# A causal mask moved from a TensorE matmul into VectorE's row-maximum pass, with the output projection split by head and a new slot order

## The chip, the core and the metric

The kernel runs on one core of one Trainium2 chip. TensorE (PE) multiplies matrices and writes its results to PSUM; VectorE (DVE), ScalarE (ACT) and GpSimd (POOL) do the elementwise work; SyncE (SP) issues the DMAs. Each engine works through its own instructions in order, and engines wait for each other on semaphores. The metric is the time of one execution on the device in microseconds (us); lower is better.

## The reference, cut to what matters

One transformer block with adaptive layer norms, 8 sequences of 1024 tokens, width 512, 4 heads of 128, a feed-forward part of width 2048:

```
mod = (silu(c) @ Wmod) -> sa, ca, ga, sb, cb, gb
h = layernorm(x) * (1 + ca) + sa
q, k, v = h @ wq, h @ wk, h @ wv      # per head; rotary embedding on half of q and k
s = q @ k.T / 128;  s = s - 1e30 * (i < j)          # causal mask
p = softmax(s);  o = p @ v
x = x + ga * (concat(o) @ wo)
h = layernorm(x) * (1 + cb) + sb
x = x + gb * (relu(h @ W1 + b1) @ W2 + b2)
```

All of it is float32. The kernel splits each float32 operand into a high and a low part and multiplies with three matmuls (the helper `three`, lines 324 to 326).

## The kernel before, in words

The program has four stages on TensorE: projections of 16 chunks of 512 tokens (up to about 600 us), attention over 32 heads (8 sequences of 4; about 600 to 1390 us), the first feed-forward product with the second layer norm of the next sequence beside it, and the second feed-forward product. The order on every engine is written out by hand; there is no scheduler.

**Slots.** Attention goes by slots, 12 to a head (`SLOTS`). For head g, the scores of row tile i (128 queries against (i+1)*128 keys, `scores`) stand in slot 12g + `SCORE_SLOT[i]`. For them DVE takes the negated row maximum (`maxima`, line 1291), ACT the exponential with a row sum (`exps`, line 981, into the tile `probs`), DVE the reciprocal of the sum (`inverse`, line 1298), and POOL multiplies the row by it (`normalise`, line 1579; of tile 7 DVE does half, line 1302). The probabilities are then turned on PE in 12 chunks (`turn_probs`, line 765): chunks 0 to 3 hold 4, 3, 2, 1 blocks of 128 for the first 512 queries (group 0), chunks 4 to 7 hold 4 blocks each and chunks 8 to 11 hold 4, 3, 2, 1 for the last 512 (group 1). ACT copies a turned chunk to its high part (`turned_high`, line 990), DVE takes the low part (`turned_low`, line 1308), and PE multiplies it with v (`attend`, lines 324 to 326, tile names pT and v). Chunk c is attended in slot c + `LAG`, and chunk c + 1 is turned at the start of that slot. There are two buffers for turned chunks and two for scores. After a group's last chunk ACT and DVE move its sum to `oT_hi` and `oT_lo` (lines 1005 and 1318).

**PE's order in a slot** is: turn chunk c + 1, the scores of the slot if it has any (`filler`), a whole unit of the output projection if the slot has one, attend chunk c. **DVE's** is (`slot_work`): low part of chunk c + 1, maximum of the slot's scores, reciprocal of the slot before, residual of the slot's unit (line 1326), low part of a finished group, and in slot 10 the low part of the next v.

**Mask.** Where a row tile ends, one more matmul (line 748, bfloat16, `ident16` by `mask16`) adds -1e30 above the diagonal to the last 128 columns in PSUM.

**Output projection.** A unit is 128 output columns of 512 tokens: 4 heads by 3 matmuls (`output`), accumulated in one of the two banks `o_ps` that `attend` also uses. The 8 units of a sequence are placed in the slots of the next sequence's heads by `OUTPUT_AT`, those of sequence 6 by `OUTPUT_EARLY` in heads 28 to 30, four of the last sequence by `OUTPUT_LAST` behind head 31, and four behind the last slot. Heads 0 to 3 have no units beside them.

**Behind the last head** the second layer norm of sequence 0 (`sums`, `centre2`, squares, two DMA round trips, `scale2`) must be done before the first feed-forward matmul. Its work on DVE begins in head 31.

## Time and profile before

| | us |
|---|---|
| median of 3 runs | 2764.92 (2763.28 to 2769.22) |
| the profiled execution | 2763.94, of which its span 2762.1 |
| PE busy | 2655.1 (96% of the span) |
| DVE busy | 1643.9 (60%) |
| POOL, ACT busy | 1261.9, 1244.3 |

The span goes from the first instruction to the last one's end. PE's busy share is high in every stage, so what counts is PE's own work and the short waits between. Matmuls overlap in the records: one of 512 columns is shown as 0.39 us, but the next starts 0.23 us after it. So what a matmul costs is read from one start to the next.

### The profile page before, as it was taken

Reading aid. Unit: us, or ns where it says so; the run is one execution under the profiler, and the core shown is the slowest. Engines: PE = TensorE matmul, PEld = TensorE weight load, DVE = VectorE, ACT = ScalarE, POOL = GpSimd, SP = SyncE. Lnnn points to the kernel's source line nnn. Section 1 sums busy time; section 2 is a strip of 40 time slices with the busy share of each in tenths; the row PEclk is TensorE's granted clock in tenths of the full one; section 3 lists DMA queues with packets and bytes.
Section 4 is the critical chain, followed back from the end, with each engine's and each line's share of the span. In section 5 each row is a group of like instructions: output and inputs, shape, how many; then the busy total and the mean of one; then the engine's idle time right before and its main releaser. Section 6 shows DMA issues by size and latency. Waiting matters only on the chain.

```text
span 2762.1 us, 34751 instructions
## 1 busy us (share of the span) xinstructions
PE 2655.1 (96%) x12680; PEld 2177.0 (79%) x12680; DVE 1643.9 (60%) x2556; ACT 1244.3 (45%) x2251; POOL 1261.9 (46%) x801
## 2 busy tenths in 40 slices
PE   3999999999999999999889999999999899999999
PEld 1787888877888888888777888888887688888887
DVE  4454554447776767776855454454443866777776
ACT  2333333347666666665634333333333544444443
POOL 2333344459677777776556454555444310110110
PEclk7999999999999999999999999999999999999999
DMA  5887888742333333333255455555565587777775
GB/s 177 221 196 144 188 178 188 159 148 78 111 108 103 115 115 99 104 107 122 73 183 198 176 202 210 198 183 179 214 235 211 193 285 249 235 253 249 254 254 172
DMA packets 260970, 488.10 MB, mean 177 GB/s; under 512 B 45744, under 2 KB 82864, under 8 KB 260800
## 3 DMA queue, kind: packets, MB, share of 16 engines
q1 hardware_dynamic: 260800, 485.89, 56.8%
q8 instruction: 100, 1.64, 0.3%
q14 instruction: 70, 0.57, 0.1%
HBM read 284.35 MB, written 201.46 MB: 176 GB/s over the span
## 4 chain that ended last, share of the span: by engine, by line
PE 86%; DVE 6%; POOL 3%; DMA 2%; issue 1%; ACT 1%; SPq 1%; DVEq 0%; ACTq 0%; POOLq 0%
PE banks L324 27%; PE banks L326 27%; PE banks L325 27%; PE banks L765 4%; DVE neg_max L1291 1%; POOL probs L1579 1%; DVE pT_lo L1308 1%; PE banks L748 1%; PE banks L684 1%; DMA ln_stats<-mean_rstd 1%; POOL w_s L1637 0%; POOL w L1637 0%; DVE oT_lo L1318 0%; DMA operand<-a_operands 0%; DVE x_out L1445 0%
## 5 line engine op out<-in xcount | busy, mean ns | idle before, releaser
L1579 POOL TENSOR_SCALAR probs<-probs,inv_sum 128x512 f32<-128x512 f32 (+6 forms) x256 | 427.2, 1680 | 106.1 <-DVE inv_sum L1298 105.5
L1098 ACT ACTIVATE operand_hi<-operand 128x512 fp32r<-128x512 f32 x448 | 281.3, 634 | 324.1 <-PE banks L326 273.1
L1423 DVE TENSOR_TENSOR operand_lo<-operand,operand_hi 128x512 fp32r<-128x512 f32 x448 | 328.5, 754 | 163.0 <-ACT operand_hi L1098 160.1
L324 PE MATMUL banks<-h2T_hi,w_hi 128*128 128x512 f32 x1024 | 400.1, 391 | 5.9 <-POOL w_lo L1596 4.1
L326 PE MATMUL banks<-h2T_hi,w_lo 128*128 128x512 f32 x1024 | 400.1, 391 | 0.0
L325 PE MATMUL banks<-h2T_lo,w_hi 128*128 128x512 f32 x1024 | 400.0, 391 | 0.0
L324 PE MATMUL banks<-operand_hi,w_combo_hi 128*128 128x512 f32 x896 | 351.3, 392 | 14.6 <-DVE operand_lo L1423 14.2
L325 PE MATMUL banks<-operand_lo,w_combo_hi 128*128 128x512 f32 x896 | 349.6, 390 | 0.0
L326 PE MATMUL banks<-operand_hi,w_combo_lo 128*128 128x512 f32 x896 | 349.6, 390 | 0.0
L1075 ACT ACTIVATE a_stage<-banks,b_columns 128x512 f32<-128x512 f32 x256 | 173.3, 683 | 266.6 <-PE banks L326 250.9
L990 ACT ACTIVATE pT_hi<-banks 128x512 fp32r<-128x512 f32 (+3 forms) x384 | 187.8, 490 | 229.4 <-PE banks L765 229.1
L1308 DVE TENSOR_TENSOR pT_lo<-banks,pT_hi 128x512 fp32r<-128x512 f32 (+3 forms) x384 | 212.6, 554 | 105.3 <-ACT pT_hi L990 104.9
L1644 POOL TENSOR_SCALAR x_out<-x_out,mod_columns 128x1024 f32<-128x1024 f32 x32 | 59.8, 1890 | 444.7 <-DMA x_out<-x1T 444.6
L324 PE MATMUL banks<-hT_hi,wqk_hi 128*128 128x512 f32 x512 | 201.5, 394 | 32.1 <-DVE hT_lo L1262 32.1
L324 PEld LDWEIGHTS banks<-h2T_hi,w_hi 128*128 128x128 f32 x1024 | 192.9, 188 | 48.4 <-POOL w_lo L1596 4.6
L325 PEld LDWEIGHTS banks<-h2T_lo,w_hi 128*128 128x128 f32 x1024 | 192.9, 188 | 41.0
L326 PEld LDWEIGHTS banks<-h2T_hi,w_lo 128*128 128x128 f32 x1024 | 192.9, 188 | 40.4
L324 PEld LDWEIGHTS banks<-operand_hi,w_combo_hi 128*128 128x128 f32 x896 | 168.8, 188 | 56.0 <-DVE operand_lo L1423 16.6
L1291 DVE TENSOR_REDUCE neg_max<-banks 128x1 f32<-128x128 f32 (+7 forms) x256 | 192.5, 752 | 29.1 <-PE banks L748 23.5
L325 PE MATMUL banks<-hT_lo,wqk_hi 128*128 128x512 f32 x512 | 200.2, 391 | 0.0
L326 PE MATMUL banks<-hT_hi,wqk_lo 128*128 128x512 f32 x512 | 200.2, 391 | 0.0
L1630 POOL TENSOR_TENSOR a_stage<-a_stage 128x512 f32<-128x512 f32 x64 | 108.5, 1695 | 200.3 <-ACT a_stage L1075 192.0
(145 smaller groups left out, 5653.2 us busy)
## 6 DMA issues: line engine op xcount, KB each, us to landing
operand<-a_operands SPq DMA_DIRECT2D x224, 512.0 KB, 4.9
a_operands<-a_stage SPq DMA_DIRECT2D x64, 1024.0 KB, 4.4
a_operands<-a_stage SPq DMA_DIRECT2D x64, 768.0 KB, 3.6
qk_rows<-qk_stage SPq DMA_DIRECT2D x128, 256.0 KB, 4.1
xn<-in_x SPq DMA_DIRECT2D x16, 1024.0 KB, 6.2
xt<-in_xT SPq DMA_DIRECT2D x16, 1024.0 KB, 8.3
v_rows<-v_stage SPq DMA_DIRECT2D x64, 256.0 KB, 3.9
x_res<-in_xT SPq DMA_DIRECT2D x64, 256.0 KB, 3.0
```

Source lines behind the costliest of these rows:

```text
L324: pe.matmul(out, a_hi, b_hi, start=start, stop=False)
L325: pe.matmul(out, a_hi, b_lo, start=False, stop=False)
L326: return pe.matmul(out, a_lo, b_hi, start=False, stop=stop)
L765: ins = pe.transpose(pT_ps[c % 2][:, o:o + P], probs[:, col:col + P], ident[:])
L990: act.activation(pT_hi[:, c % 2, c0:], pT_ps[c % 2][:, c0:], ACT.Copy).then_inc(pT_hi_done, 1)
L1075: act.activation(a_stage[:, n % 2, tile, :], a_ps[(4 * n + q) % 4], ACT.Relu, bias=b1_cols[:, block:block + 1]).then_inc(relu_done, 1)
L1098: act.activation(op_hi[step % RINGS][:], operand[:, r % 4, step % 2, :], ACT.Copy).then_inc(op_hi_done, 1)
L1291: dve.tensor_reduce(neg_max[:, g % 2, i:i + 1], s_ps[n % 2][:, 0:(i + 1) * P], AX.X, ALU.max, negate=True).then_inc(max_done, 1)
L1308: dve.tensor_tensor(pT_lo[:, c % 2, c0:], pT_ps[c % 2][:, c0:], pT_hi[:, c % 2, c0:].bitcast(F32), ALU.subtract).then_inc(pT_lo_done, 1)
L1423: dve.tensor_tensor(op_lo[step % RINGS][:], operand[:, step // 2 % 4, step % 2, :], op_hi[step % RINGS][:].bitcast(F32), ALU.subtract).the ...
L1579: pool.tensor_scalar(p, p, inv_sum[:, g % 2, i:i + 1], None, ALU.mult).then_inc(norm_done, 1)
L1630: pool.tensor_tensor(x[:, 5, :], x[:, 2, :], x[:, 4, :], ALU.subtract).then_inc(t2_done, 1)
```

## The change

Three things. (1) The mask matmul goes. `mask` becomes a tile of 1024 columns, zero but for its last 128, which hold the triangle. `maxima` becomes one `tensor_tensor_reduce` that reads the scores and the right end of the mask, writes -(scores + mask) back in place and gives its minimum, the negated maximum, as accumulator; `exps` then takes the exponential with scale -1. (2) A unit of the output projection is issued in parts of one head (3 matmuls), two parts to a slot: of the first unit of a head the parts stand in slots 5 and 8 (bank 1), of the second in slots 11 and 0 of the next (bank 0). All heads from 4 to 31 have two units. (3) The scores move to new slots, `LAG` is 10, and the splitting of q, k and v moves with them; the loads on SP follow. Some tiles change places, and the first load of the layer norm's group waits for the scores of head 30.

```diff
-Q_SPLIT, K_SPLIT, V_SPLIT = 1, 4, 10
-SCORE_SLOT = [-2, -1, 1, 2, 4, 5, 7, 8]
-LAG = 9
+Q_SPLIT, K_SPLIT, V_SPLIT, V_LOW = 0, 5, 3, 5
+SCORE_SLOT = [-1, 0, 1, 3, 4, 6, 7, 9]
+LAG = 10
...
-OUTPUT_AT = [(0, 3), (0, 6), (1, 0), (1, 3), (2, 0), (2, 3), (3, 0), (3, 3)]
-OUTPUT_EARLY = [(0, 2), (0, 4), (0, 6), (1, 0), (1, 2), (1, 4), (1, 6), (2, 0)]
-OUTPUT_LAST = [(0, 2), (0, 4), (0, 6), (0, 8)]
+FIRST_PARTS = {5: [0, 1], 8: [2, 3]}
+SECOND_PARTS = {11: [0, 1], 0: [2, 3]}
+LAST_AT = [3, 5, 7, 9]
...
             def scores(g, i):
-                        ins = pe.matmul(s_ps[n % 2][:, i * P:end], ident16[:], mask16[:], start=False, stop=True)
...
             for slot in range(8, LAST_SLOT + 1):
                 c = slot - LAG
...
-                filler(slot)
+                if slot % SLOTS == 0:
+                    parts(slot)
+                row(slot)
+                if slot % SLOTS > 0:
+                    parts(slot)
                 if c >= 0:
                     attend(c)
...
             def output(u, h, bank_, groups, units):
+                if h == 0:
+                    pe.wait_ge(oT_lo_done, max(2 * (H * b + H - 1) + c + 1, groups))
+                    if units > 0:
+                        pe.wait_ge(x1_done, units)
...
             def exps(g, i):
-                               bias=neg_max[:, par, i:i + 1], accum_out=row_sum[:, par, i:i + 1]).then_inc(exp_done, 1)
+                               bias=neg_max[:, par, i:i + 1], scale=-1.0, accum_out=row_sum[:, par, i:i + 1]).then_inc(exp_done, 1)
...
             def maxima(g, i):
-                dve.tensor_reduce(neg_max[:, g % 2, i:i + 1], s_ps[n % 2][:, 0:(i + 1) * P], AX.X, ALU.max,
-                                  negate=True).then_inc(max_done, 1)
+                s = s_ps[n % 2][:, 0:(i + 1) * P]
+                dve.tensor_tensor_reduce(out=s, in0=s, in1=mask[:, (NT - 1 - i) * P:], scale=-1.0, scalar=-3.0 * MASKED, op0=ALU.add,
+                                         op1=ALU.min, accum_out=neg_max[:, g % 2, i:i + 1]).then_inc(max_done, 1)
...
             def slot_work(slot):
+                unit = finished_at(slot)
+                if unit and unit[1] == 0:
+                    residual(*unit)
                 found = scores_at(slot)
                 if found:
                     maxima(*found)
...
-                if at == V_SPLIT and 0 <= g < HEADS - 1:
-                    v_low(g + 1)
+                if 0 < g < HEADS and at == V_LOW:
+                    v_low(g)
...
             def load_group(f):
+                if f < 2:
+                    sp.wait_ge(scores_done, NT * (HEADS - 1))
...
-                if slot == LAST_SLOT - 30:
+                if slot == LAST_SLOT - 22:
                     load_group(0)
                     load_group(1)
```

PE before, where head 13 ends its scores and head 14 (k_98, q_96) begins: turned chunks are L765, the mask L748, v_101 is head 13's v.

```order
L326 MATMUL banks<-pT_hi,v_101 128x512
L765 MATMUL banks<-ident,probs 128x128 x2
L324 MATMUL banks<-k_98,q_96 128x128
L325 MATMUL banks<-k_98,q_96 128x128
L326 MATMUL banks<-k_98,q_96 128x128
L748 MATMUL banks<-mask_51,ident_50 128x128
L324 MATMUL banks<-pT_hi,v_101 128x384
L325 MATMUL banks<-pT_lo,v_101 128x384
L326 MATMUL banks<-pT_hi,v_101 128x384
L765 MATMUL banks<-ident,probs 128x128
```

The same place after (v_100 is head 13's v, turned chunks are L774):

```order
L337 MATMUL banks<-pT_hi,v_100 128x512
L774 MATMUL banks<-ident,probs 128x128 x2
L335 MATMUL banks<-k_97,q_95 128x128
L336 MATMUL banks<-k_97,q_95 128x128
L337 MATMUL banks<-k_97,q_95 128x128
L335 MATMUL banks<-oT_hi,wo_hi 128x512
L336 MATMUL banks<-oT_lo,wo_hi 128x512
L337 MATMUL banks<-oT_hi,wo_lo 128x512
L335 MATMUL banks<-oT_hi,wo_hi 128x512
L336 MATMUL banks<-oT_lo,wo_hi 128x512
L337 MATMUL banks<-oT_hi,wo_lo 128x512
L335 MATMUL banks<-pT_hi,v_100 128x384
```

The mask is gone, and two parts of a unit (six matmuls with oT) stand between the first scores of the next head and chunk 1.

DVE before, from the last maximum of head 13 to the half row that DVE normalises (L1302):

```order
L1308 TENSOR_TENSOR pT_lo<-banks,pT_hi 128x512
L1291 TENSOR_REDUCE neg_max<-banks 128x1
L1298 RECIPROCAL inv_sum<-row_sum 128x1
L1318 TENSOR_TENSOR oT_lo<-banks,oT_hi 128x512
L1308 TENSOR_TENSOR pT_lo<-banks,pT_hi 128x384
L1298 RECIPROCAL inv_sum<-row_sum 128x1
L1302 TENSOR_SCALAR probs<-probs,inv_sum 128x512
L1308 TENSOR_TENSOR pT_lo<-banks,pT_hi 128x256
```

The same place after:

```order
L1327 TENSOR_TENSOR pT_lo<-banks,pT_hi 128x512
L1310 ISA banks,neg_max<-banks,mask 128x1024
L1310 ISA neg_max 128x1
L1337 TENSOR_TENSOR oT_lo<-banks,oT_hi 128x512
L1327 TENSOR_TENSOR pT_lo<-banks,pT_hi 128x384
L1317 RECIPROCAL inv_sum<-row_sum 128x1
L1321 TENSOR_SCALAR probs<-probs,inv_sum 128x512
L1327 TENSOR_TENSOR pT_lo<-banks,pT_hi 128x256
```

Each maximum is now two instructions, the pass and one that writes its accumulator, and the low part of the finished group (oT_lo) stands right behind the widest of them.

## Rows read from the trace of the kernel before

**Rows 1.** The page, part 1: busy time, share and instructions of each engine
```profile
PE 2655.1 (96%) x12680; PEld 2177.0 (79%) x12680; DVE 1643.9 (60%) x2556; ACT 1244.3 (45%) x2251; POOL 1261.9 (46%) x801
```

**Rows 2.** Busy time in one stretch (PE, PEld, DVE, ACT, POOL), PE's clock, DMA share, GB/s
```profile
671.00:1258.00 587.00, 572.54 (x3360) 478.77 (x3358) 412.25 (x815) 367.18 (x790) 434.19 (x241) 1.00 0.34 108
```

**Rows 3.** Waits of PE from 671 to 1258 us: total us, times, longest
```profile
PE banks L324 <- DVE pT_lo L1308: 14.9, 30, 0.5
```

**Rows 4.** Timeline of DVE, line 1302, one in each head: start and duration, us
```profile
610.56 0.49 DVE L1302 TENSOR_SCALAR probs<-probs,inv_sum 128x512 f32<-128x512 f32 x1
...
670.87 0.49 DVE L1302 TENSOR_SCALAR probs<-probs,inv_sum 128x512 f32<-128x512 f32 x1
...
940.40 0.49 DVE L1302 TENSOR_SCALAR probs<-probs,inv_sum 128x512 f32<-128x512 f32 x1
...
964.71 0.48 DVE L1302 TENSOR_SCALAR probs<-probs,inv_sum 128x512 f32<-128x512 f32 x1
...
989.78 0.48 DVE L1302 TENSOR_SCALAR probs<-probs,inv_sum 128x512 f32<-128x512 f32 x1
...
1258.71 0.48 DVE L1302 TENSOR_SCALAR probs<-probs,inv_sum 128x512 f32<-128x512 f32 x1
...
1362.65 0.49 DVE L1302 TENSOR_SCALAR probs<-probs,inv_sum 128x512 f32<-128x512 f32 x1
```

**Rows 5.** Timeline of PE around one mask matmul
```profile
905.62 0.27 PE L326 MATMUL banks<-k,q 128*128 128x128 f32 x1
905.74 0.23 PE L748 MATMUL banks<-mask,ident 128*128 128x128 bf16 x1
905.77 0.47 PE L324 MATMUL banks<-pT_hi,v 128*128 128x512 f32 x1
906.09 0.39 PE L325 MATMUL banks<-pT_lo,v 128*128 128x512 f32 x1
906.32 0.39 PE L326 MATMUL banks<-pT_hi,v 128*128 128x512 f32 x1
```

**Rows 6.** Timelines of PE, ACT and DVE where a head's last scores end
```profile
935.61 0.60 PE L765 MATMUL banks<-ident,probs 128*128 128x128 f32 x4
...
936.25 0.60 ACT L990 ACTIVATE pT_hi<-banks 128x512 fp32r<-128x512 f32 x1 [1.35 <-PE banks L765]
...
936.88 0.69 DVE L1308 TENSOR_TENSOR pT_lo<-banks,pT_hi 128x512 fp32r<-128x512 f32 x1 [0.39 <-ACT pT_hi L990]
...
937.20 0.40 PE L326 MATMUL banks<-k,q 128*128 128x512 f32 x1
...
937.70 1.23 DVE L1291 TENSOR_REDUCE neg_max<-banks 128x1 f32<-128x1024 f32 x1
938.84 0.15 DVE L1298 RECIPROCAL inv_sum<-row_sum 128x1 f32<-128x1 f32 x1
938.91 0.67 DVE L1318 TENSOR_TENSOR oT_lo<-banks,oT_hi 128x512 fp32r<-128x512 f32 x1
...
940.10 0.44 PE L324 MATMUL banks<-pT_hi,v 128*128 128x384 f32 x1 [0.49 <-DVE pT_lo L1308]
```

**Rows 7.** Groups of instructions by line and form: count, busy us, mean ns, idle before
```profile
L1291 DVE TENSOR_REDUCE neg_max<-banks 128x1 f32<-128x1024 f32 x24 | 29.4, 1225 | 3.3
L1308 DVE TENSOR_TENSOR pT_lo<-banks,pT_hi 128x512 fp32r<-128x512 f32 x144 | 98.9, 687 | 58.4 <-ACT pT_hi L990 58.4
L1326 DVE SCALAR_TENSOR_TENSOR x_res<-banks,mod_columns,x_res 128x512 f32<-128x512 f32 x48 | 36.0, 751 | 60.3 <-PE banks L326 60.3
...
L1445 DVE SCALAR_TENSOR_TENSOR x_out<-u_sum,mod_columns,x_out 128x512 f32<-128x512 f32 x64 | 46.1, 771 | 5.9 <-POOL x_out L1644 3.5 <-ACT u_sum L1089 2.4
...
L981 ACT ACTIVATION_READ_ACCUMULATOR probs<-banks,neg_max 128x1 f32 x256 | 50.7, 198 | 0.0
```

**Rows 8.** Timeline of PE, first feed-forward matmul; line 473, landing of the group loads
```profile
1412.16 0.80 PE L324 MATMUL banks<-h2T_hi,w_hi 128*128 128x512 f32 x1 [4.15 <-POOL w_lo L1596]
...
DMA to landing us min/median/max: 5.8/8.3/11.3
```

110 lines of the change are left out of this document (56 added, 54 removed), and 4 rows, old and new, of the table PLACE.

## The prediction

> **What bounds the kernel now.** The page's first part says TensorE: 2655.1 us of 2762.1 [rows 1]. The busy time of a stretch says how close: from 671 to 1258 us, where heads 4 to 27 run with the output projection beside them, PE is shown busy for 572.5 of 587 us, DVE for 412 and POOL for 434, at full clock [rows 2]. So there PE's own work sets the time, and its idle rest is one wait, for the low part of a turned chunk, 14.9 us in 30 times [rows 3]. The line that comes once in every head gives the head's length: 24.31 us from 940.40 to 964.71, 25.07 from there to 989.78 (one head in four, the first of a sequence), and 587.84/24 = 24.49 on average from 670.87 to 1258.71 [rows 4]. From 610.56 to 670.87 three heads without projection take 20.10 each [rows 4]. The last stretch, from 1258.71 to the first feed-forward matmul at 1412.16, is 153.5 us for four heads and the layer norm behind them [rows 4, 8]. Of that, 49.5 us lie behind head 31's row at 1362.65 [rows 4]. The change touches nothing that I can find on the path of the projections before or the feed-forward part after.
>
> **The mask matmul.** It is shown as 0.23 us, which is not its price. The next matmul starts 0.03 to 0.04 us behind it, but that one's own step is 0.32 us (905.77 to 906.09), where a 512-wide one has 0.23 (906.09 to 906.32) [rows 5]. So the mask costs 0.035 + 0.09 = 0.126 us of PE's time, 1.01 us in a head of 8, 32 us in 256. All of it is on the path where PE is the bound.
>
> **The waits of before.** In a usual head the row at 940.10 shows 0.49 us of idle time [rows 6]; from the mask before it to this matmul 0.72 us pass instead of 0.04, so 0.68 us is lost. The first head of a sequence loses 25.07 - 24.31 = 0.76 more. Mean: 0.68 + 0.76/4 = 0.87. PE's work in a head is then 24.49 - 0.87 = 23.62 us, and 23.62 - 1.01 = 22.61 without masks. Cutting the units into parts moves matmuls and adds none.
>
> **The new pass on DVE.** No row shows a pass that reads PSUM and a tensor, writes PSUM and accumulates. The nearest: a maximum over 1024 columns 1.225 us; at 512 columns a subtraction from PSUM and SBUF 0.687, one with two operations and a scalar 0.751 [rows 7]. These go at one element a step, about 1.04 ns (1.225 - 0.687 over 512 is 1.05). ACT's instruction that writes an accumulator is shown as 0.198 [rows 7]; on DVE a small instruction takes 0.07 from its start to the next one's (938.84 to 938.91) [rows 6]. I take the pass as long as the maximum of today and 0.08 to 0.10 for the second instruction: 8 x 0.09 = 0.7 us a head on an engine that is busy 412/24 = 17.2 us of 24.5. The bounds are 0 (the writing instruction hides, which the maximum must do too) and 0.26 for each (0.20 and the 0.06 between 0.751 and 0.687). A gain on DVE I exclude: nothing is taken away there. The engine's sum is no bound; what counts is who waits behind the pass.
>
> **The waits of after**, walked through a head with those durations:
> - PE's steps: three matmuls take 0.69 us at 512 columns, by the same slope 0.53 at 384 and 0.36 at 256, and 0.28 to 0.34 at 128 (0.12 from 905.62 to the mask [rows 5]). Four turned blocks are shown as 0.60 with the last one's full 0.27 in it [rows 6], so 0.11 each.
> - Slot 11. The parts of the second unit need the bank of group 1, so the low part of oT, which now stands right behind the 1024-wide pass. From the end of the last scores PE has chunk 11 (0.28), the turning of chunk 1 (0.33), chunk 0 (0.69), the turning of chunk 2 (0.22) and the first scores (0.28): it is at the parts after 1.80 us. DVE starts about 0.25 after the scores (937.70 against 937.20 + 0.23), takes 1.23 + 0.08, then 0.67 for oT [rows 6], and with 0.05 to the semaphore is done after 2.25. PE waits 0.45.
> - Slot 2. A chunk of 4 blocks needs 0.64 us to ACT, 0.63 to DVE, 0.69 there and 0.05 back, 2.01 in all [rows 6]. Slot 2 has neither scores nor parts: between turning and attending chunk 4 stand 0.44 + 0.53 + 0.28 + 0.44 = 1.69. PE waits 0.33. Slot 3 is short by another 0.03.
> - Elsewhere parts or scores cover the 2.01. In slots 9 to 0, where the wait of before was, two parts now stand ahead of chunk 1 and two ahead of chunk 2; they are the cover of the long DVE queue (pass, oT, two low parts, half a row), and it would cost 0.9 without them. The first head of a sequence is like the others.
>
> Sum 0.81. A head takes 22.61 + 0.81 = 23.42 us; 24 x (24.49 - 23.42) = 25.7 us saved.
>
> **Heads 0 to 3.** No parts, so 24 x 0.23 = 5.5 us less: 17.1 of work. Waits are 20.10 - (23.62 - 5.5) = 2.0 now and about 1.6 then (0.36 in slots 2 and 3, 1.2 in slots 11 and 0 without cover). 18.9 for 20.1, three times 1.2, and 1.0 of masks in head 0, whose scores stand among the projections: 4.6 us.
>
> **Head 28 to the feed-forward part.** Three heads at 23.4 are 70.2. In head 31 DVE gets two sums of the layer norm behind slots 4 and 7, each four passes of 0.69 us or more [rows 7] and a handoff to ACT of 0.7, about 3.6 us, now with v's low part and a residual between: the walk goes on to lose 3.9 us of PE's time, so 27.3. Then the chain of the layer norm, whose first matmuls stand behind two parts now (1.4) with a residual in DVE's queue (0.7): 49.5 + 2.1 = 51.6. Sum 149.1 for 153.5, 4.4 saved. The group's load moves from 13 slots ahead of its use to 5, some 13 us in the walk since SP is there early; its landing takes up to 11.3 [rows 8], so it hides, and costs a wait of DVE if the queue is 2 us later.
>
> On SP the other loads keep five slots or more; POOL gives a head 434/24 = 18.1 us of normalising and splitting [rows 2], below 23.4. Two casts and a wait at the start go, beside work: nothing.
>
> **Sum:** 25.7 + 4.6 + 4.4 = 34.7 us off 2763.9, the profiled execution's own time, 2729.2; the median of the runs is 1.0 above that execution, so 2730.
>
> **Rivals.**
> A. *The pass costs more.* Each 0.1 us on the 1024-wide pass goes whole into slot 11's wait and, by the passes of slot 1, about as much again into slots 2 and 3. At the upper bound (0.17 more than taken) it is 0.36 us a head, 28 times, 10 us: 2741, and up to 2755 if the write to PSUM adds as much again.
> B. *The pass runs at half speed*: the slower side. Then 1024 columns take 2.3 us; the walk gives waits of 1.8 (slot 11), 0.2 (slot 10), 0.8 and 0.3 (slots 2 and 3), 3.1 in all, a head of 25.7: 24 x 1.2 = 29 us lost, about 3 in heads 1 to 3 and 8 behind head 27, together 2804. It decides from about 0.5 us more on the widest pass on, 1.75 us instead of 1.23, where the waits eat 0.87 - 0.81 + 1.01 = 1.07 us a head. Against it: the pass reads one tensor from PSUM and one from SBUF, as the rows of 0.687 and 0.751 do. For it: no row of DVE has an accumulator with a second tensor.
> C. *The waits vanish*, because ACT and DVE hand on earlier than my walk says: 24 x 0.8 = 19 us more, 2711.
> D. *The gain is given back* in places that I don't see (POOL's last half row, the layer norm's load late in head 31, where the stretch already waits): 2765, no change.
>
> The half speed of B is a rule of the Trainium skill, "Vector Engine (DVE) Microarchitecture Reference", section 7, "Points that are easy to get wrong": an instruction of the scalar-tensor-tensor shape with two SBUF sources that aren't bfloat16 runs at half throughput, as both read ports are used and none is left for the accumulator. By its letter it spares this pass. The trace disagrees in part: the sum with two SBUF sources is at full speed, 771 ns at 512 columns [rows 7], but has no accumulator.
>
> **Chances.** The forecast 0.58, A 0.17, C 0.08, B 0.11, D 0.06. The range, 2708 to 2758, holds the forecast, A and C. Faster by over 0.2% (5.5 us, about what a measurement of this kernel can tell from no change) 0.83, within 0.04, slower 0.13; D splits between the last two.
>
> **What would show it.** The pass's rows: 1.2 to 1.3 us at 1024 columns, and a second instruction of 0.1 to 0.2. Heads of 23.4 us by the half-row line, all four alike. PE's waits: one on oT in slot 11 of about 0.45, one on the low part of chunk 4 of about 0.3. The first feed-forward matmul at about 1412 - 35 = 1377 us. Wrong would be: a pass above 1.75 us, DVE at over 90% in the stretch, or a last stretch longer than 153 us.

## The result, and the profile of the changed kernel

| | before | after |
|---|---|---|
| device time, median of 4 runs each (range) | 2764.1 us (2760.4 to 2769.2) | 2735.0 us (2734.0 to 2736.5) |
| profiled execution: time / span | 2763.9 / 2762.1 us | 2734.0 / 2732.2 us |
| ratio, 95% interval | | 0.9895 [0.988, 0.991] |
| first to last row of heads 4 to 27, per head | 24.49 us | 23.40 us |

The change takes 29 us off, 1.05%. The forecast was 34 us off, 2730, in a range of 2708 to 2758. The page of the changed kernel, part 1 (busy us, share of the span, instructions of each engine), and then part 5, the group of the new pass (out<-in, forms, count, busy us and mean ns, idle before it):

```profile
PE 2630.3 (96%) x12424; PEld 2171.1 (79%) x12424; DVE 1647.3 (60%) x2810; ACT 1247.4 (46%) x2251; POOL 1272.8 (47%) x802
```
```profile
L1310 DVE CUSTOM_DVE_ANT_0 banks<-banks,mask 128x128 f32<-128x128 f32 (+7 forms) x256 | 194.5, 760 | 29.1 <-PE banks L337 27.3
```

PE has 256 instructions less, the masks, and 24.8 us less of busy time [rows 1]. DVE's busy time grew by 3.4 us, POOL's by 10.9.

**Where the time went.** The row that comes once in a head, now line 1321 on DVE, gives the stretches (start and duration in us):

```profile
611.88 0.49 DVE L1321 TENSOR_SCALAR probs<-probs,inv_sum 128x512 f32<-128x512 f32 x1
...
672.37 1.20 DVE L1321 TENSOR_SCALAR probs<-probs,inv_sum 128x512 f32<-128x512 f32 x1
...
905.97 0.49 DVE L1321 TENSOR_SCALAR probs<-probs,inv_sum 128x512 f32<-128x512 f32 x1
...
929.40 0.48 DVE L1321 TENSOR_SCALAR probs<-probs,inv_sum 128x512 f32<-128x512 f32 x1
...
1234.04 0.49 DVE L1321 TENSOR_SCALAR probs<-probs,inv_sum 128x512 f32<-128x512 f32 x1
...
1331.74 0.49 DVE L1321 TENSOR_SCALAR probs<-probs,inv_sum 128x512 f32<-128x512 f32 x1
```

As the end of the attention part I take the 97th feed-forward matmul, because the first ones have waits among them. It stands at 1434.75 us before and at 1405.29 after.

| stretch, us | before | after | saved | forecast |
|---|---|---|---|---|
| start to head 0's row | 610.56 | 611.88 | -1.3 | 1.0 |
| heads 1 to 3 | 60.31 | 60.49 | -0.2 | 3.6 |
| heads 4 to 27 | 587.84 | 561.67 | 26.2 | 25.7 |
| heads 28 to 31 | 103.94 | 97.70 | 6.2 | 6.5 |
| head 31's row to the landmark | 72.10 | 73.55 | -1.4 | -2.1 |
| landmark to the end | 1327.4 | 1326.9 | 0.4 | 0 |
| sum | | | 29.9 | 34.7 |

Only part of the first line is scatter. Up to there nine of the experiments below (e3, e5 to e12) run the changed kernel's program with at most small edits, and their row for head 0 stands anywhere from 609.32 to 612.99 us; but the whole spread is there already at the 1201st matmul of TensorE, among the projections (329.97 us in e9, 333.63 in e11). From that matmul (331.97 before, 332.55 after) to head 0's row it is 278.59 us before and 279.34 after, and 279.31 to 279.36 in those nine; with the new pass in the old order (e1) it is 277.75. So the new order loses 0.75 us there, where 1.0 was to be gained. The masks do go: TensorE's last projection matmul comes 0.75 us sooner. But behind it stands a wait on chunk 0 that the kernel before has not (timeline of PE, after):

```profile
609.36 0.47 PE L335 MATMUL banks<-pT_hi,v 128*128 128x512 f32 x1 [1.27 <-DVE pT_lo L1327]
```

What was missed is this and, above all, the second line.

**The pass.** Groups of DVE's instructions by line and form, from 672 to 1234 us (count, busy us, mean ns, idle before):

```profile
L1310 DVE CUSTOM_DVE_ANT_0 banks<-banks,mask 128x1024 f32<-128x1024 f32 x24 | 29.6, 1232 | 1.6
...
L1310 DVE DVE_READ_ACCUMULATOR2_ANT neg_max<- 128x1 f32 x192 | 27.3, 142 | 0.0
...
L1310 DVE CUSTOM_DVE_ANT_0 banks<-banks,mask 128x128 f32<-128x128 f32 x24 | 7.0, 290 | 0.0
```

A sum, a scale and a minimum that read PSUM and SBUF, write PSUM and accumulate take 1.232 us over 1024 columns, where the bare maximum took 1.225 [rows 7]. The second instruction is shown as 0.142 us. What it costs is less, as the next view shows.

**The waits.** The place of [rows 6], in the same head of the changed kernel; timelines of PE and of DVE:

```profile
926.21 0.39 PE L337 MATMUL banks<-k,q 128*128 128x512 f32 x1
...
928.16 0.27 PE L337 MATMUL banks<-k,q 128*128 128x128 f32 x1
928.53 0.50 PE L335 MATMUL banks<-oT_hi,wo_hi 128*128 128x512 f32 x1
```
```profile
926.64 1.23 DVE L1310 CUSTOM_DVE_ANT_0 banks<-banks,mask 128x1024 f32<-128x1024 f32 x1
927.79 0.14 DVE L1310 DVE_READ_ACCUMULATOR2_ANT neg_max<- 128x1 f32 x1
927.79 0.69 DVE L1337 TENSOR_TENSOR oT_lo<-banks,oT_hi 128x512 fp32r<-128x512 f32 x1
928.39 0.55 DVE L1327 TENSOR_TENSOR pT_lo<-banks,pT_hi 128x384 fp32r<-128x384 f32 x1
```

The accumulator's instruction and the low part of oT have the same start, 927.79: the instruction of 0.14 us takes no time of the next one's, which starts 1.15 us behind the start of the pass, as it did behind the bare maximum (1.14 [rows 6]). PE steps from 928.16 to 928.53, 0.37 us where such a matmul's step is 0.11, so 0.26 us are lost on oT. The profile shows only 0.10 of it as idle, so in the following I count steps, not the idle time, wherever "lost" is written. The other wait is in slot 2, on chunk 4 (timeline of PE):

```profile
910.58 0.62 PE L774 MATMUL banks<-ident,probs 128*128 128x128 f32 x4
911.43 0.47 PE L335 MATMUL banks<-pT_hi,v 128*128 128x512 f32 x1 [0.22 <-DVE pT_lo L1327]
```

The last of the four transposes starts 0.27 us, its own length, before their common end, so at 910.93, and elsewhere the matmul behind it follows 0.03 later. Here it starts at 911.43: 0.47 lost. The wait of [rows 6] at chunk 1 is gone. A head loses 0.73 us in all and lasts 23.43, the first of a sequence like the others; PE's own work is 22.70.

### The profile page after: what moved, and what is told of

It is laid out like the page before. It is cut to its first block, busy times and chain, and to the rows that moved or that the text cites. A ratio compares the mean times of both kernels' runs of the same rounds, so it can differ in the third digit from the quotient of the medians.

```text
span 2732.2 us, 34495 instructions
## 1 busy us (share of the span) xinstructions
PE 2630.3 (96%) x12424; PEld 2171.1 (79%) x12424; DVE 1647.3 (60%) x2810; ACT 1247.4 (46%) x2251; POOL 1272.8 (47%) x802
## 4 chain that ended last, share of the span: by engine, by line
PE 83%; DVE 7%; POOL 3%; DMA 2%; ACT 2%; issue 1%; SPq 1%; DVEq 0%; ACTq 0%; POOLq 0%
PE banks L335 27%; PE banks L337 26%; PE banks L336 26%; PE banks L774 3%; DVE banks L1310 2%; DVE pT_lo L1327 1%; DMA ln_stats<-mean_rstd 1%; POOL probs L1597 1%; ACT pT_hi L1005 1%; DVE oT_lo L1337 1%; PE banks L697 1%; POOL w_s L1655 0%; POOL w L1655 0%; DMA qk_rows<-qk_stage 0%; DVE x_group L1410 0%
## 5 line engine op out<-in xcount | busy, mean ns | idle before, releaser
L1597 POOL TENSOR_SCALAR probs<-probs,inv_sum 128x512 f32<-128x512 f32 (+6 forms) x256 | 436.9, 1713 | 164.4 <-DVE inv_sum L1317 161.9
L1310 DVE CUSTOM_DVE_ANT_0 banks<-banks,mask 128x128 f32<-128x128 f32 (+7 forms) x256 | 194.5, 760 | 29.1 <-PE banks L337 27.3
```

What stands on the lines that cost most here:

```text
L1310: dve.tensor_tensor_reduce(out=s, in0=s, in1=mask[:, (NT - 1 - i) * P:], scale=-1.0, scalar=-3.0 * MASKED, op0=ALU.add, op1=ALU.min, accum ...
L1597: pool.tensor_scalar(p, p, inv_sum[:, g % 2, i:i + 1], None, ALU.mult).then_inc(norm_done, 1)
```

## The experiments

The table gives time and ratio as measured, and head lengths from the same row as above. "Lost" is for a usual head.

| kernel | time, us | ratio to before | heads 1 to 3 | heads 4 to 27 | lost |
|---|---|---|---|---|---|
| before | 2764.1 | | 20.10 | 24.49 | 0.68 |
| after | 2735.0 | 0.9895 [0.988, 0.991] | 20.16 | 23.40 | 0.73 |
| e1_pass_only | 2748.1 | 0.9934 [0.9921, 0.9946] | 20.10 | 23.91 | 0.79 |
| e2_order_only | 2752.0 | 0.9950 [0.9937, 0.9962] | 20.28 | 23.96 | 0.43 |
| e3_whole_units | 2747.0 | 0.9934 [0.9920, 0.9947] | 20.16 | 23.81 | 1.19 |
| e4_longer_pass | 2749.2 | 0.9938 [0.9926, 0.9951] | 20.70 | 23.84 | 1.20 |
| e5_pool_relief | 2738.7 | 0.9905 [0.989, 0.992] | 20.87 | 23.41 | |
| e6_pool_load | 2740.7, one run | | 21.37 | 23.41 | |
| e7_residual_first | 2736.9 | 0.9899 [0.9882, 0.9915] | 20.55 | 23.41 | |
| e8_residual_and_weights | 2737.6 | 0.9899 [0.9884, 0.9913] | 20.55 | 23.43 | |
| e9_tail_chain | 2727.4 | 0.9873 [0.9857, 0.9890] | 20.15 | 23.41 | |
| e10_tail_vector_shift | 2728.2, one run | | 20.17 | 23.41 | |
| e11_v_low_early | 2729.3 | 0.9871 [0.9855, 0.9888] | 20.35 | 23.39 | |
| e12_no_low_q_k | 2732.3, one run | | 19.85 | 23.38 | |

### The pass or the order? e1_pass_only and e2_order_only

The new pass in the old order:

```diff
-SCORE_SLOT = [-1, 0, 1, 3, 4, 6, 7, 9]
-LAG = 10
+SCORE_SLOT = [-2, -1, 1, 2, 4, 5, 7, 8]
+LAG = 9
...
-FIRST_PARTS = {5: [0, 1], 8: [2, 3]}
-SECOND_PARTS = {11: [0, 1], 0: [2, 3]}
...
+OUTPUT_AT = [(0, 3), (0, 6), (1, 0), (1, 3), (2, 0), (2, 3), (3, 0), (3, 3)]
```

> The order, slots and whole units of the kernel before, with the new DVE pass and no mask matmul. If the two parts of the change add up as the prediction has them, a head of 4 to 27 has 22.6 us of work and the waits of before (0.87) with a little more of them, since the pass and its second instruction are about 0.1 longer and the mask no longer covers chunk 1 (0.13 each): 23.6 to 23.7 us against 24.49 before and 23.40 after, about 2740 us. If the gain comes from the order instead, heads stay at 24.2 or more. Heads 1 to 3 (20.10 before, 20.16 after): if the new slot table is what ate the gain there, they show 19.1 to 19.4; if the pass on DVE ate it, they stay at 20.1.

And the new order with the mask matmul and the plain maximum:

```diff
+                    if diagonal:
+                        ins = pe.matmul(s_ps[n % 2][:, i * P:end], ident16[:], mask16[:], start=False, stop=True)
...
-                dve.tensor_tensor_reduce(out=s, in0=s, in1=mask[:, (NT - 1 - i) * P:], scale=-1.0, scalar=-3.0 * MASKED, op0=ALU.add,
-                                         op1=ALU.min, accum_out=neg_max[:, g % 2, i:i + 1]).then_inc(max_done, 1)
+                dve.tensor_reduce(neg_max[:, g % 2, i:i + 1], s_ps[n % 2][:, 0:(i + 1) * P], AX.X, ALU.max,
+                                  negate=True).then_inc(max_done, 1)
```

> The changed kernel's order, slots and parts, with the mask matmul and the plain maximum of before. Theory: heads 4 to 27 have the work of before, 23.62 us, and waits of about 0.45 (slot 11 shorter, as DVE's pass is, and the mask as cover): 24.1 us against 24.49; heads 1 to 3 are longer than before, 21.0, since the table without parts leaves slots 8, 10 and 11 open; together with the stretch at the end about 2758 us. Rival: the order is worth nothing or costs, heads 24.4 or more, 2764 or above.

Each gives some half of it: 0.66% and 0.50%, against 1.05% together. The forecasts were about 2740 and 2758 us; e1 came 8 us slower and e2 6 us faster. The waits of PE over heads 4 to 27 (total us, times, longest), e1 first, then e2, then the changed kernel:

```profile
PE banks L323 <- DVE pT_lo L1314: 18.7, 31, 0.6
```
```profile
PE banks L338 <- DVE pT_lo L1331: 1.0, 2, 0.6
```
```profile
PE banks L335 <- DVE pT_lo L1327: 7.2, 26, 0.7
```

In the old order the pass lengthens the one wait of before (14.9 us in 30 times [rows 3]) to 18.7 us in 31 times, in a usual head from 0.68 to 0.79 us lost. That much was in the forecast. The head falls to 23.91 and not to the 23.6 to 23.7 expected because PE's own work is 22.95 us, not 22.6: the masks are worth less there than they were priced. In the new order without the pass there is hardly a wait left, since the mask matmuls themselves are cover: 23.96, better than the 24.1 expected. Free of its waits a head of e2 is 24.04 - 0.43 = 23.61 us of PE's work and one of the changed kernel 22.70. The eight masks are worth 0.91 there, and in the old order (24.31 - 0.68 = 23.63 against 23.74 - 0.79 = 22.95) only 0.68, against 1.01 in my working. My price charged every mask with the longer step of the matmul behind it. That step is no property of masks: the matmul at 911.43 above, behind transposes, steps 0.31 us too, and where transposes stand near, it stays when the mask goes. Why the masks are worth less in the old order than in the new, no run separates.

### The cover of the parts: e3_whole_units

```diff
-FIRST_PARTS = {5: [0, 1], 8: [2, 3]}
-SECOND_PARTS = {11: [0, 1], 0: [2, 3]}
+FIRST_PARTS = {8: [0, 1, 2, 3]}
+SECOND_PARTS = {0: [0, 1, 2, 3]}
```

> The changed kernel with each unit of the output projection in one piece again, in slots 8 and 0, so that slots 5 and 11 have none. The prediction says that chunk 1 in slot 11 would wait about 0.9 us without the parts, in place of the 0.45 on the bank: heads of 4 to 27 23.9 us, 28 times 0.45, about 2747 us. Rival: cover there is worth nothing, since DVE's queue is the limit anyway: 23.4 us, 2735.

The usual head grows by 0.42 to 0.46 us, and the wait is where the forecast put it, on the low part of chunk 1 in slot 11 (timeline of PE in e3):

```profile
931.74 0.44 PE L335 MATMUL banks<-pT_hi,v 128*128 128x384 f32 x1 [0.56 <-DVE pT_lo L1327]
```

So the order of the parts is worth about 0.45 us a head. The forecast's aside, that this place "would cost 0.9 without them", takes away all the parts, which no run did; e3 moves two of the four from ahead of chunk 1 to ahead of chunk 2.

### Does a longer pass go whole into the wait? e4_longer_pass

```diff
+                if i == NT - 1:
+                    dve.tensor_reduce(spare[:], mask[:, 0:384], AX.X, ALU.max)
```

> The changed kernel with one more DVE instruction, a maximum over 384 columns of the mask tile, about 0.47 us of DVE's time, ahead of the widest pass of each head. Theory of the prediction: it goes whole into the wait of slot 11, which stands behind the low part of oT, so heads 4 to 27 go from 23.40 to 23.8 or 23.9, and the whole by 13 to 16 us to about 2750. Rival: there is slack between pass and parts, and the heads grow by less than 0.15, the whole by less than 5.

DVE and PE at the place of the 928.53 matmul, in e4:

```profile
933.01 0.55 DVE L1311 TENSOR_REDUCE spare<-mask 128x1 f32<-128x384 f32 x1
933.48 1.23 DVE L1313 CUSTOM_DVE_ANT_0 banks<-banks,mask 128x1024 f32<-128x1024 f32 x1
```
```profile
935.37 0.50 PE L336 MATMUL banks<-oT_hi,wo_hi 128*128 128x512 f32 x1 [0.56 <-DVE oT_lo L1340]
```

The added instruction takes 0.47 us of DVE's time, from its start to the pass's. The idle time on oT goes from 0.10 to 0.56 and the usual head from 23.43 to 23.90. DVE's time ahead of oT goes whole into PE's wait, as rival A said for slot 11; the wait in slot 2 stays as it was, since slot 1's passes were left alone. e4's heads 1 to 3 take 20.70 us, but 1.1 us of the 1.6 more is head 3 with the clock at 0.92, which is taken up in the last section. On the same scale the change's 1.09 us a head would be gone with some 1.1 us more of DVE's time ahead of the waits; no run went that far.

### Heads 1 to 3: e5_pool_relief, e6_pool_load, e11_v_low_early, e12_no_low_q_k

These heads were to fall from 20.10 to 18.9 us and stayed. They stayed in e1 and e2 too (20.10 and 20.28, where 21.0 was forecast for e2), so neither the slot table nor the pass alone is the reason. The second of them in the changed kernel (timeline of PE, the five rows with an idle time), and its window (us, then busy us of PE, PEld, DVE, ACT, POOL, PE's clock, DMA share, GB/s):

```profile
632.98 0.38 PE L335 MATMUL banks<-pT_hi,v 128*128 128x256 f32 x1 [0.44 <-DVE pT_lo L1327]
...
633.89 0.33 PE L774 MATMUL banks<-ident,probs 128*128 128x128 f32 x1 [0.29 <-POOL probs L1597]
...
636.05 0.47 PE L335 MATMUL banks<-pT_hi,v 128*128 128x512 f32 x1 [0.24 <-DVE pT_lo L1327]
...
649.50 0.47 PE L335 MATMUL banks<-pT_hi,v 128*128 128x512 f32 x1 [0.41 <-DVE pT_lo L1327]
...
651.61 0.44 PE L335 MATMUL banks<-pT_hi,v 128*128 128x384 f32 x1 [0.68 <-DVE pT_lo L1327]
```
```profile
631.68:652.01 20.33, 18.27 (x110) 15.39 (x109) 15.79 (x40) 16.14 (x36) 20.33 (x13) 1.00 0.32 84
```

PE loses 0.63 + 0.45 + 0.47 + 0.66 + 0.84 = 3.05 us in five places. And POOL is busy for 20.33 of 20.33 us, and for 19.27 of 20.36 in the head behind: here it also makes low parts of the output weights, two in head 1 and two in head 2, which it doesn't in later heads. The kernel before shows it nearly full as well, for 19.82 of 20.28 us in its head 2. Which of the two holds the head? First POOL's work was moved to DVE:

```diff
+                if at == 3 and 0 < g < H:
+                    dve.wait_ge(q_hi_made, g + 2)
+                    dve.tensor_tensor(q[(g + 1) % 2][:, 1, :], q_f32(g + 1)[:], q[(g + 1) % 2][:, 0, :].bitcast(F32),
+                                      ALU.subtract).then_inc(q_lo_made, 1)
...
-                    pool.tensor_tensor(wo_lo[:, h, :], wo_stage[:, h, :], wo_hi[:, h, :].bitcast(F32), ALU.subtract
+                    dve.tensor_tensor(wo_lo[:, h, :], wo_stage[:, h, :], wo_hi[:, h, :].bitcast(F32), ALU.subtract
```

> The changed kernel, but in heads 1 to 3 VectorE, not GpSimd, makes the low part of the next head's q (2.4 us on GpSimd), and all four low parts of the output weights (1.3 us each). Question: why heads 1 to 3 take 20.16 us as before the change, and not the 18.9 that I forecast. Theory: GpSimd. In the three heads of the changed kernel it is shown busy for 20.0 of 20.0 us between 632 and 652 us, 18.9 of 20 between 652 and 672. Relieved of 2.4 + 1.7 = 4.1 us a head it needs some 16, and the heads fall to about 18.9, the forecast (17.1 to 17.3 of TensorE's own steps and about 1.6 of waits): 3.5 to 4 us off the whole, 2731. Rival: the chain from scores over maximum, exponential, sum and normalising to the turned blocks is too short of lead in slots without parts, whatever GpSimd does; then the heads stay at 20.0 to 20.2 or grow by VectorE's added 1.2 to 2, and the whole is 2735 to 2738.

The wait on POOL is gone and the heads are longer, 21.03, 21.38 and 20.19. In the second one DVE is busy for 17.76 us instead of 15.79, and PE waits for a low part in six places instead of four. That, and 2738.7 us for the 2731 of the theory, is the rival's outcome, but the run can't decide: what it took from POOL it laid on the engine for which PE waits. The run the other way:

```diff
+                if g > 0:
+                    pool.tensor_tensor(q[g % 2][:, 1, 0:512], q_f32(g)[:, 0:512], q[g % 2][:, 0, 0:512].bitcast(F32), ALU.subtract
+                                       ).then_inc(q_half, 1)
+                    pool.wait_ge(q_half, g)
```

> The changed kernel, but GpSimd does half of the subtraction for every head's low q twice: one more instruction over 512 columns, 1.2 us, in every head from the first on. Theory (GpSimd is the bound of heads 1 to 3, with 20 of 20.2 us, and not of the later ones, with 18.1 of 23.4): heads 1 to 3 grow by 1.0 to 1.2 each, to about 21.3; heads 4 to 27 stay within 0.1 of 23.40. Rival (GpSimd is busy but nobody waits for it): heads 1 to 3 stay within 0.3 of 20.16. Time 2738 by the first, 2735 by the rival.

On average the theory's number comes out, 21.37, but not as it said. Heads 1 and 2 are as before (19.83 and 20.36 for 19.80 and 20.33), and head 3 takes 23.93. POOL first falls behind at nobody's expense, and then PE waits for it (timeline of PE, and a window of 5 us with its busy time and clock; ahead of it the clock is 0.92, behind it 0.89):

```profile
655.82 1.11 PE L775 MATMUL banks<-ident,probs 128*128 128x128 f32 x4 [2.32 <-POOL probs L1602]
```
```profile
655.00:660.00 5.00, 4.18 (x17) 0.50 0.04 16
```

Of the 3.6 us more in head 3, 2.3 are that wait, and the rest comes with the clock's drop behind it. Later heads don't notice the 1.2 us (23.41), as the theory said. Next, one suspect on DVE's side:

```diff
-                if 0 < g < HEADS and at == V_SPLIT:
+                if 0 < g < HEADS and at == (1 if g < H else V_SPLIT):
...
-                if 0 < g < HEADS and at == V_LOW:
+                if 0 < g < HEADS and at == (2 if g < H else V_LOW):
```

> The kernel e9_tail_chain, but in heads 1 to 3 the head's v is split earlier: its high part on ScalarE in slot 1 instead of 3, its low part on VectorE (1.21 us at 642.93 in the changed kernel) in slot 2 instead of 5. Question: where the fourth of the five waits of such a head comes from, 0.41 us at +17.8 us in the profile, which my walk did not have; TensorE stands there on the low part of chunk 0, whose high part stands on ScalarE behind the exponentials of tile 6, and these behind the row passes of tiles 5 and 6 on VectorE. Theory: VectorE is late with those passes because v's low part stands ahead of them; with it 3 slots earlier, where VectorE is idle for 1.33 us, that wait goes and a head takes 19.7 to 20.0 instead of 20.15 to 20.35, unless the 1.2 us appear as a longer wait on chunk 4 in slot 2. Rival: the waits in such heads are only the missing cover of slots without scores, and the queue's content does not matter: the same five waits and 20.15 a head. The whole 2727 or 1 less either way, so the verdict is read from the rows.

The wait that was to go stayed as it was (timeline of PE in e11, the place of the 649.50 row):

```profile
651.16 0.47 PE L335 MATMUL banks<-pT_hi,v 128*128 128x512 f32 x1 [0.40 <-DVE pT_lo L1337]
```

Theory wrong. The rival's "same five waits" is wrong too: those on chunk 2 and on POOL went from 0.44 and 0.29 of idle time to under 0.1, the one on chunk 4 grew from 0.24 to 0.51, and one of 0.21 came up on the chunk behind it. The length did not move: from head 0's row to head 4's it is 83.07 us here and 83.02 in e9, whose program is otherwise the same. Waits that change places while the sum stays point to something else that paces the stretch. The last run takes work from POOL and gives it to nobody:

```diff
...
+                n = 64 if g in (2, 3, 4) else T
-                pool.tensor_tensor(k[g % 2][:, 1, :], k_f32(g)[:], k[g % 2][:, 0, :].bitcast(F32), ALU.subtract
+                pool.tensor_tensor(k[g % 2][:, 1, 0:n], k_f32(g)[:, 0:n], k[g % 2][:, 0, 0:n].bitcast(F32), ALU.subtract
```

> The changed kernel, but for the q and k of heads 2 to 4, which GpSimd splits in heads 1 to 3, it makes only 64 of 1024 columns of the low part; the other columns keep an earlier head's low part, so this part of the computation is left out. GpSimd loses some 2.3 us twice a head and no other engine gains an instruction, which the kernel that gave GpSimd's work to VectorE could not keep apart. Question, with that one and the one with 1.2 us more on GpSimd: what holds heads 1 to 3 at 20.16 us on average, and two of them at 20.33 to 20.36, in nearly all kernels. Theory: GpSimd, busy for 20 of 20 us between 632 and 652; freed of 4.6 us it needs 15.4, and heads 1 to 3 fall to 19.5 or below, with the wait on its normalised tile (0.29 us at +2.2) gone. Rival: GpSimd is only the next limit, 0.3 to 0.4 us below, and the chain of handoffs from scores over VectorE and ScalarE to the turned blocks sets the head; then they stay at 20.0 to 20.35 and the four waits for a low part on VectorE keep their sizes (0.44, 0.24, 0.41, 0.68).

The window of the same head in e12, and the first of its three rows with an idle time (the others are 0.42 us on chunk 0 and 0.68 on chunk 1):

```profile
631.03:650.89 19.86, 18.06 (x110) 15.36 (x109) 15.37 (x40) 16.07 (x36) 16.66 (x13) 1.00 0.27 81
```
```profile
634.91 0.47 PE L335 MATMUL banks<-pT_hi,v 128*128 128x512 f32 x1 [0.68 <-DVE pT_lo L1327]
```

Both theories have a part. POOL did pace heads 2 and 3 and pushed its backlog into head 4: they fall from 20.33 and 20.36 to 19.86, and head 4 from 22.57 to 21.85; from head 0's row to head 4's it is 1.67 us, in one execution of e12. But 0.5 us below POOL stands the next limit, the handoffs for the low parts, where PE still loses 0.18 + 0.92 + 0.67 + 0.84 = 2.6 us a head. Head 0 to 1, which had no POOL wait, is the same in both, 19.80 and 19.82. The theory's 19.5 or below and the rival's 20.0 to 20.35 were both missed. So 18.9 was out of reach by two causes. Why chunk 0 is late in slot 10, when v's low part is not the reason, stays open.

### The end of the attention part: e7 to e10

Behind head 31's row the forecast had +2.1 us and +1.4 came, but not by its mechanism. PE's waits from head 31's row to the landmark, before and after (total us, times, longest; left out are 3.5 and 2.9 us on turned chunks and 1.4 on oT in both):

```profile
PE banks L324 <- POOL w_lo L1596: 4.1, 1, 4.1
...
PE banks L324 <- DVE x_res L1326: 1.9, 1, 1.9
```
```profile
PE banks L335 <- DVE x_res L1345: 7.1, 1, 7.1
```

A wait of 7.1 us for a residual has taken the place of 4.1 for weights and 1.9 for a residual. DVE's timeline (the number behind x is that of instructions in the row) says what stood ahead of the residual:

```profile
1365.54 5.40 DVE L1410 TENSOR_SCALAR x_group<-x_group,mod_columns 128x512 f32<-128x512 f32 x4
1370.87 5.68 DVE L1418 TENSOR_TENSOR h2T_lo<-x_group,h2T_hi 128x512 fp32r<-128x512 f32 x4
1376.47 0.74 DVE L1345 SCALAR_TENSOR_TENSOR x_res<-banks,mod_columns,x_res 128x512 f32<-128x512 f32 x1
```

The layer norm's eight instructions stand between two residuals, and PE's last unit needs the second one. First the residuals were taken ahead, DVE's queue alone:

```diff
+                if u == 8 * B - 4:
+                    affine(0, 0)
+                    affine(0, 1)
+                if u == 8 * B - 3:
+                    affine(0, 2)
+                    affine(0, 3)
+                    for m in range(KB):
+                        h2T_low(0, m)
```

> The changed kernel, but behind the last head VectorE takes the residual of unit 29 between the first two and the last two scale-and-shift instructions of the first layer norm group, and the residual of unit 30 ahead of the second group's, instead of each behind a group's eight instructions. Theory: the 7.08 us for which TensorE stands at 1377 us (for a residual, while VectorE goes through the group's eight instructions from 1365.5 to 1376.5) are this order alone. Then the wait goes, the last unit of the projection runs at 1370, and the first feed-forward matmul stands at about 1377.5 instead of 1382.6, when the first group's low part is there. What takes its place: the second block of low weights is made by GpSimd at 1380.9 to 1383.7, behind the other group, so 12 matmuls on, TensorE waits for it until about 1384, as it did in the kernel before (4.1 us there). Of the 5 us some 2 are left: the landmark 96 matmuls into the feed-forward part goes from 1405.3 to about 1403, the whole 2733. Rival: the wait is the layer norm's own chain and the residual only its last link; then the first feed-forward matmul stays at 1382 and the time at 2735.

Then the weights as well, between the groups on ScalarE and GpSimd, and their load ahead of the last stores:

```diff
                 for m in range(KB):
                     normalised2(f, m)
-            w1_high(1)
+                if f == 0:
+                    w1_high(1)
...
                         for m in range(KB):
                             scale2(f, m)
-            w1_low(1)
+                        if f == 0:
+                            w1_low(1)
```

> As the one before, and also the second block of feed-forward weights is split between the two layer norm groups instead of behind both (its load ahead of the last stores, ScalarE's high part behind the first group's four instructions, GpSimd's low part behind the first group's four products). Theory: with both waits gone the feed-forward part starts at about 1377 and goes on without a stop: landmark at 1400 instead of 1405.3, the whole 2730. Rival: the second group, now 2.6 us later on GpSimd, becomes the wait at the third step, 5.4 us behind the start, or the reordered loads land later: then landmark at 1403 or later and no more gain than the kernel with the residual alone, 2733.

The rows of PE with a wait, in e7 and then in e8:

```profile
1373.94 0.47 PE L335 MATMUL banks<-oT_hi,wo_hi 128*128 128x512 f32 x1 [1.88 <-DVE x_res L1345]
...
1385.67 0.79 PE L335 MATMUL banks<-h2T_hi,w_hi 128*128 128x512 f32 x1 [4.09 <-POOL w_lo L1621]
```
```profile
1374.17 0.47 PE L335 MATMUL banks<-oT_hi,wo_hi 128*128 128x512 f32 x1 [2.32 <-DVE x_res L1346]
...
1388.14 0.55 PE L335 MATMUL banks<-h2T_hi,w_hi 128*128 128x512 f32 x1 [3.95 <-DVE h2T_lo L1419]
```

In e7 the first feed-forward matmul comes 4 us earlier and 4.1 us are given back at once, as expected; that a wait of 1.9 us on a residual is left, and that nothing of the 2 us is kept, was not. In e8 the second group is late instead: the rival. From head 27's row to the landmark it is 171.0 and 170.9 us, against 171.25 of the changed kernel, and the medians are 2736.9 and 2737.6 us for forecasts of 2733 and 2730. Three orders, one length. So the next step takes time out of the chain. In e9 ScalarE does scale and shift, SyncE stores unit 26 and loads residual 29 ahead of the rows of deviations, and VectorE makes the second weights' low part:

```diff
+            def affine_act(f, m):
+                b, c = divmod(f, 2)
+                act.wait_ge(scaled2, f * KB + m + 1)
+                act.activation(xg[:, c, m, :], xg[:, c, m, :], ACT.Identity, bias=column(SB, m, b), scale=column(CB, m, b)
+                               ).then_inc(affine2, 1)
...
-                if slot == LAST_SLOT - 2:
-                    deviation_to_rows(0)
-                if slot == LAST_SLOT - 1:
-                    deviation_to_rows(1)
+            store_x1(8 * B - 6)
+            deviation_to_rows(0)
+            load_res(8 * B - 3)
             store_x1(8 * B - 5)
+            deviation_to_rows(1)
             load_res(8 * B - 2)
             load_w1(1)
```

> The changed kernel with the end of the attention part taken apart in another way, since moving the residual or the weights alone only moved the wait (7.08 us on a residual; then 1.88 on a residual and 4.10 on weights; then 2.32 and 3.95 on the second group's low part). Here ScalarE, not VectorE, does the scale and shift of the two layer norm groups (0.63 us an instruction, where VectorE beside GpSimd takes 1.5), one instruction ahead of its rounding; VectorE takes residual 29 behind one low part, residuals 30 and 31 ahead of the second group, and makes the second weights' low part in GpSimd's place; SyncE stores unit 26 and loads residual 29 ahead of the rows of deviations. Theory: the chain of the layer norm, scale on GpSimd and shift on VectorE slowing each other, is what the stretch waits for in all three versions. Then the first group is ready at about 1372.5 instead of 1376.5, the first feed-forward matmul stands at 1373 instead of 1382.6, the second group is ready at about 1378.5 when it is asked for, and the landmark 96 matmuls on is at 1396 to 1398 instead of 1405.3 (by the time from head 27's row: 162 to 164 us instead of 171.25); the whole about 2727. Rival: the chain ahead (rows of deviations landing at 1363.8, residuals' loads) decides, and only another wait takes the place again: then 169 to 171 us and 2733 to 2735.

And the same with the scale and shift back on VectorE:

> As the one before, but the scale and shift stay on VectorE. It tells the order of the queues from the engine: if the two engines slowing each other is the cause, the first group is late by about 4 us (first feed-forward matmul at 1376 to 1377) and the time from head 27's row to the landmark is 166 to 168 us; if the order of the queues was all, it is as in the one before, within 1 us.

PE's rows with a wait in e9:

```profile
1369.42 0.47 PE L335 MATMUL banks<-oT_hi,wo_hi 128*128 128x512 f32 x1 [1.33 <-DVE x_res L1355]
...
1373.32 0.50 PE L335 MATMUL banks<-h2T_hi,w_hi 128*128 128x512 f32 x1 [0.90 <-DVE h2T_lo L1428]
...
1379.86 0.50 PE L335 MATMUL banks<-h2T_hi,w_hi 128*128 128x512 f32 x1 [0.77 <-DVE h2T_lo L1428]
```

From head 27's row to the landmark: 165.2 us in e9 (forecast 162 to 164) and 166.8 in e10 (166 to 168), for 171.25. Of the 6.0 us the queues' order on SyncE, VectorE and GpSimd together gives 4.5, the change of engine 1.5, less than the 4 that I had put on it. And those 1.5 are not time waited: by steps the waits on residuals and on the layer norm's low parts behind head 31's row sum to 3.5 us in e9 and 3.4 in e10. But in e10 one of them is of 2.9 us, and behind it seven matmuls step 0.43 us instead of 0.23; in e9 none is above 1.5 and none of the steps behind them is that long. PE with its clock in the same window of e9 and then of e10:

```profile
1375.00:1380.00 5.00, 4.24 (x19) 1.00 0.50 182
```
```profile
1375.00:1380.00 5.00, 5.00 (x17) 0.66 0.53 191
```

In the changed kernel the slow steps behind the wait of 7.1 us cost about 2.9 us in the same way. So nearly half of what e9 gains is clock that didn't fall, and that ScalarE's shift helps by splitting the wait, not by shortening the chain, rests on one execution of e10. e9, at 2727.4 us and 0.9873 [0.9857, 0.9890] of before, and e11, which is built on it, are the fastest kernels tried. e9's interval and that of the changed kernel still touch, so for the difference between these two the stretch is the better witness.

## Why the prediction came out as it did

- **The masks** (1.01 us a head): the mechanism holds, the size was 0.91 in the new order and 0.68 in the old. PE's work in a head is 22.70 for a forecast of 22.61: the step is mis-sized by that 0.1.
- **The pass on DVE** (1.23 to 1.3 us at 1024 columns, a second instruction of 0.1 to 0.2): 1.232 and 0.142. Rival B, half speed, is out. The 0.08 to 0.10 for the second instruction was too much: the next one starts with it.
- **The waits of after** (0.45 on oT, 0.33 on chunk 4, 0.03; 0.81 in all): 0.26 and 0.47, 0.73 in all. PE was at the parts 1.83 us behind the end of the last scores, where the walk had 1.80; it went on 2.09 behind it for 2.25 (the walk's own terms add up to 2.28): DVE started 0.05 sooner, the second instruction's 0.08 is not there, and the low part's step is 0.60 where I had 0.67. Rival C, no waits, did not come. Of rival A's rule e4 shows the part for slot 11; that as much again goes into slots 2 and 3 no run tests.
- **Heads 4 to 27**: 23.40 for 23.42, 26.2 us for 25.7. Here the prediction was right, by the terms it named.
- **Heads 0 to 3** (4.6 us): the step that failed. Heads 1 to 3 fell short of it by 3.8 us and the part up to head 0's row by 2.3, of which 1.75 is the lost 0.75 us for a gain of 1.0 and the rest scatter; all other lines together came 1.3 better, and 4.8 is what the sum was off by. The step set 1.6 us of waits against 17.1 of work, which makes 18.7 and not the 18.9 it was given as. The work was right (17.3), the waits are 3.05 in head 2. The walk dropped the wait on POOL (0.45), which stood in the 2.0 of before, had nothing for chunk 0 in slot 10 (0.66), and too little for chunks 1 and 2 (0.84 and 0.63 for 1.2) and chunk 4 (0.47 for 0.36). Nor did it sum POOL: the 18.1 us that I took from the later heads lack the output weights, 1.7 us on average, and with them POOL is full at 20, as the trace of before already had it.
- **Head 28 to the feed-forward part** (4.4 us): 4.8 up to the landmark. Head 31 takes 27.40 for a forecast of 27.3. The tail behind it was right in size only. I read the row at 1412.16 [rows 8] as the first feed-forward matmul; the timeline of PE shows twelve before it, from here on:

```profile
1405.13 0.39 PE L324 MATMUL banks<-h2T_hi,w_hi 128*128 128x512 f32 x1
...
1412.16 0.80 PE L324 MATMUL banks<-h2T_hi,w_hi 128*128 128x512 f32 x1 [4.15 <-POOL w_lo L1596]
```

  So the landmark of the forecast, "about 1377", compares with nothing: the first one comes at 1382.62, and had stood at 1405.13. The residual's wait of 7.1 us was not in the prediction. It spoke of a residual in DVE's queue, 0.7 us, and did not ask what else stands in that queue when the last head ends 30 us earlier.
- **Rival D**, the gain given back where I don't see, happened on a small scale on POOL and at the layer norm, where it pointed, but not by the causes that it named: in heads 1 to 3 and by the order of DVE's queue.

## What to carry to other kernels

Walk the waits for each kind of stretch, not for the usual one alone: the same order of work without its cover had four times the waits here, and an engine that was at 79% in the long stretch was full in the short one, because of work done once. When one wait is removed and the length stays, look at the sum of the stretch and at which engine has no idle time left; waits on one engine can change places (e11) while another sets the pace. Before a row serves as a landmark, look at the rows ahead of it: a row with a wait printed on it is seldom the first of its kind.

## What the runs showed of the hardware

- **An accumulating pass at full speed.** With one source in PSUM and one in SBUF, writing PSUM and accumulating, 1.232 us for 1024 columns and 0.290 for 128, so 1.05 ns a column; the rule weighed in the prediction, on two SBUF sources, is not touched by it. The instruction that reads the accumulator, 0.142 us, delays the next by nothing.
- **VectorE and GpSimd on SBUF slow each other.** Behind the last head the subtraction of two SBUF tensors takes 0.68 us alone and 1.75 beside GpSimd's product, GpSimd's 1.29 becomes up to 1.73, and the scale and shift on VectorE is 0.53 alone and 1.51 beside it. The residual, with one source in PSUM, is 0.75 either way. Both engines then go in step, from one start to the next: 1.67 us for a subtraction and a product, which alone take 0.60 and 1.25, and 1.43 with the scale and shift, alone 0.46. The Trainium skill, "SBUF — State Buffer", section "SBUF: two separate sides", calls the shared pair of ports an exclusive lock, held for a whole instruction by whichever starts first: a VectorE instruction in a two-port mode, or with two SBUF inputs against a GpSimd one that reads SBUF, or the GpSimd one. The trace agrees in the main: one instruction of each passes in turn and both engines lose. But the loss is a little less than the other's whole instruction: 1.67 us is less than 0.60 + 1.25, and 1.43 less than 0.46 + 1.25.
- **The clock drops behind short waits too, and not in every execution.** Behind the wait of 7.1 us matmuls step 0.43 us instead of 0.23 for some 6 us, the lower of the two levels (window with the busy times of PE, PEld, DVE, ACT and POOL and PE's clock, after):

```profile
1372.00:1382.00 10.00, 4.64 (x11) 3.71 (x12) 10.00 (x14) 3.14 (x5) 4.49 (x4) 0.56 0.50 159
```

  In e7, whose program up to head 31 is the changed kernel's, the clock also fell in head 2, behind two losses of 0.62 and 0.45 us and with PE shown busy for 3.57 of 5 us. The same place in the changed kernel shows 3.59 of 5 and full clock there and behind. Windows of PE with its clock, two of e7 and then the first of after:

```profile
630.00:635.00 5.00, 3.57 (x22) 0.92 0.57 170
635.00:640.00 5.00, 5.00 (x25) 0.74 0.07 19
```
```profile
630.00:635.00 5.00, 3.59 (x25) 1.00 0.67 157
```

  The head took 21.50 us for 20.33. A difference of about 1 us in a stretch with waits is thus no verdict on an edit before the clock's column has been read; it accounts for the 20.55 of e7 and e8 in the table (head 2 of e8 took 21.45 us at a clock of 0.92) and for head 3 of e4, 21.48 us at 0.92.
